# Decoder block on one core: order of the work at the turn from projections to attention

## The edit

SyncE issues the maxima store of group 0 after it has waited for the stores of the projection stage and signalled `released`, instead of before. TensorE transposes the maxima of group 0 ahead of all score rows of group 1, instead of after four units of them. GpSimd waits for `released` after split 0 instead of after split 1, and handles two weight pieces (`EARLY`) before split 1 and two after it, ahead of the first causal mask. The remaining 24 pieces take three batches of the loop instead of four for 28.

```diff
@@ project_programs, sync @@
             for k in range(2):
                 stores(B - 2 + k, k)
-            behind["maxima"]()
 
             for k in range(2):
                 sp.wait_ge(v_out[k], 16)
@@ attend_programs @@
-        SPLIT_BATCHES = -(-len(splits) // (KVH * TT // 2))
+        EARLY = 2
+        SPLIT_BATCHES = -(-(len(splits) - 2 * EARLY) // (KVH * TT // 2))
@@ attend_programs, sync @@
-            front({"constants": constants, "first batch": first_batch, "maxima": lambda: maxima(0, 0)})
+            front({"constants": constants, "first batch": first_batch})
+            maxima(0, 0)
             load_queries(1, 1, 0)
             batch(0, 0, True, True, True)
@@ attend_programs, gpsimd @@
             split(0)
-            split(1)
             pool.wait_ge(released, 1)
             pool.sem_inc(released, -1)
+            weights(EARLY)
+            split(1)
+            weights(EARLY)
             for b in range(SPLIT_BATCHES):
                 batch(True, 1)
             with pool.Fori(SPLIT_BATCHES, B - 1):
@@ attend_programs, tensor @@
             front({"rows": first_rows})
-
-            for unit in range(AB):
-                score_rows(0, 1, unit)
             maxima(psS[0], 0)
             pe.wait_ge(exp_done, 1)
             pe.sem_inc(exp_done, -1)
-            for unit in range(AB, len(AUNITS)):
+            for unit in range(len(AUNITS)):
                 score_rows(0, 1, unit)
             pe.wait_ge(minus_set, 1)
             pe.sem_inc(minus_set, -1)
```

## The program it belongs to

```python
def _L0_attn_ref(x, Wqa, Wqb, Wkva, Wkvb, Wout, bout):
    q = (x @ Wqa @ Wqb).reshape(b, s, H, D)            # H = 16 heads, D = 16
    kv = (x @ Wkva @ Wkvb).reshape(b, s, KVH, D, 2)    # KVH = 4
    q, k = _rope(q), _rope(kv[..., 0])
    v = kv[..., 1]
    ...
    scores = jnp.einsum('bqhd,bkhd->bhqk', q, k) * scale
    scores = jnp.where(causal, -jnp.inf, scores)
    w = jax.nn.softmax(scores, axis=-1)
    out = jnp.einsum('bhqk,bkhd->bqhd', w, v).reshape(b, s, E)
    return out @ Wout + bout

x = x + _L0_attn_ref(_layernorm(x), ...)
x = x + _L0_xattn_ref(_layernorm(x), ctx_1024, ctx_1024, ...)
x = x + _L0_ffn_ref(_layernorm(x), ...)
```

## Baseline

| what | us |
|---|---|
| median of three runs | 1197.71 |
| lowest, highest run | 1190.44, 1198.07 |
| the profiled execution: own time | 1197.71 |
| the profiled execution: span | 1195.9 |
| busy in the span: PE / DVE | 1026.5 / 796.6 |
| busy in the span: ACT / POOL | 651.0 / 368.4 |

### Its profile

One profiled execution on the slowest core, in us unless ns is written; L12 is line 12 of the kernel. 1 busy time (PEld: TensorE's weight loads), 2 busy tenths in 40 slices (PEclk: granted clock), 3 DMA queues, 4 the chain that ended last, 5 costly groups with the idle time before them and its releaser, 6 DMA issues. The chain is left out here.

```text
span 1195.9 us, 23496 instructions
## 1 busy us (share of the span) xinstructions
PE 1026.5 (86%) x7133; PEld 764.8 (64%) x7133; DVE 796.6 (67%) x1737; ACT 651.0 (54%) x1155; POOL 368.4 (31%) x516
## 2 busy tenths in 40 slices
PE   3777688999999964886698999999999999998997
PEld 1444344444444424775587878788797887877986
DVE  5888886787878715865565666577565675658454
ACT  1333346777777754453446474654746547455554
POOL 0333347887343421011312221321213212221120
PEclk9777769999999996897889999999999999999999
DMA  3233544444333103367411102120121101010001
GB/s 101 84 107 107 158 135 143 147 138 122 100 102 90 38 37 135 146 250 266 163 73 53 41 32 71 70 68 13 59 71 70 59 11 70 18 71 1 20 1 36
DMA packets 56597, 103.93 MB, mean 87 GB/s; under 512 B 10256, under 2 KB 36368, under 8 KB 52432
## 3 DMA queue, kind: packets, MB, share of 16 engines
q1 hardware_dynamic: 53728, 96.29, 24.3%
q0 software_dynamic: 1920, 6.03, 1.7%
q10 hardware_dynamic: 880, 0.74, 0.2%
HBM read 63.05 MB, written 39.58 MB: 86 GB/s over the span
## 5 line engine op out<-in xcount | busy, mean ns | idle before, releaser
L817 ACT ACTIVATE p_probs<-p_psS 128x512 f32<-128x512 f32 (+1 forms) x352 | 179.6, 557 | 67.3 <-ACTq L816 66.6
L718 DVE CUSTOM_DVE_ANT_0 p_psA<-p_psA,p_mask 128x512 f32<-128x512 f32 (+1 forms) x256 | 155.1, 647 | 56.8 <-DVEq L716 55.2
L1906 DVE TENSOR_TENSOR p_hl<-p_h,p_hh 128x512 fp32r<-128x512 f32 x128 | 100.7, 789 | 120.9 <-DVEq L1905 120.2
L1723 ACT ACTIVATE p_h<-p_psG,w_columns 128x512 f32<-128x512 f32 x128 | 88.2, 689 | 128.4 <-ACTq L1722 127.6
L848 PE MATMUL p_psA<-p_ks,p_qs 96*128 96x512 bf16 (+3 forms) x512 | 141.8, 313 | 13.2 <-PEq L846 12.0
L867 PE MATMUL p_psS<-p_qs,p_ks 99*128 99x256 bf16 (+3 forms) x512 | 129.4, 305 | 18.3 <-PEq L892 15.0
L2188 PE MATMUL p_psY<-p_n,p_hh 128*128 128x256 f32 x512 | 106.7, 291 | 8.3 <-PEq L2179 4.7
L737 POOL TENSOR_SCALAR_AFFINE_SELECT p_probs<-p_probs 128x512 f32<-128x512 f32 x128 | 80.6, 636 | 92.0 <-POOLq L736 89.9
L2188 PEld LDWEIGHTS p_psY<-p_n,p_hh 128*128 128x128 f32 x512 | 86.1, 196 | 16.3 <-issue 15.1
L867 PEld LDWEIGHTS p_psS<-p_qs,p_ks 99*128 99x128 bf16 x512 | 44.4, 98 | 75.2 <-issue 56.5
L1724 ACT ACTIVATE p_hh<-p_psG,w_columns 128x512 fp32r<-128x512 f32 x128 | 87.5, 683 | 0.0
(11 more groups left out here) (260 smaller groups left out, 2753.0 us busy)
## 6 DMA issues: line engine op xcount, KB each, us to landing
p_n<-n_parts SPq DMA_DIRECT2D x16, 1024.0 KB, 6.0
p_qs<-q_parts SPq DMA_DIRECT2D x192, 64.0 KB, 2.2
o_sums<-p_o SPq DMA_DIRECT2D x32, 256.0 KB, 2.1
n_parts<-p_nh SPq DMA_DIRECT2D x8, 1024.0 KB, 3.9
n_parts<-p_nl SPq DMA_DIRECT2D x8, 1024.0 KB, 6.8
q_parts<-p_part SPq DMA_DIRECT2D x48, 128.0 KB
p_x<-in_x_dram SPq DMA_DIRECT2D x8, 512.0 KB, 4.4
p_o<-o_sums SPq DMA_DIRECT2D x16, 256.0 KB
```

Source lines behind the costliest of these rows:

```text
L718: nc.vector.tensor_tensor_reduce(out=bank[:, 0:w], in0=bank[:, 0:w], in1=mask[:, S - w:S], scale=1.0, scalar=MASKED, op0=ALU.add, op1=ALU.max,
L817: nc.scalar.activation(probs[:, g % 2, at:at + n * w], psS[place(s, turn) % SB][:, 0:n * w], ACT.Exp, scale=SCALE).then_inc(exp_done, 1)
L1723: nc.scalar.activation(h[:, s, :], psG[s][:, :], ACT.Gelu, bias=bias[:, m:m + 1])
L1906: nc.vector.tensor_tensor(hl[:, s, :], h[:, s, :], hh[:, s, :].bitcast(F32), ALU.subtract).then_inc(h_parts, 1)
```

## Expected

The prediction took a chain, not an engine's load, to set the start of the attention loop. Its terms were +2.1 +1.5 -0.4 = +3.2 us; it predicted 1200.5 us, range 1193 to 1206 us.

## Timing with the edit

The edit cost 0.62% of the run time.

| what | before | after |
|---|---|---|
| median, us | 1195.78 (12 runs) | 1203.29 (12 runs) |
| lowest to highest, us | 1189.71 to 1202.2 | 1198.09 to 1206.95 |
| ratio, 95% interval | | 1.0062 [1.0039, 1.0085] |
| profiled execution: own time / span, us | 1197.71 / 1195.9 | 1200.01 / 1198.2 |

The kernel became slower by 0.62%, about 7.5 us by the medians. The forecast was +2.8 us on the three runs known then (1197.71 to 1200.5), and 1203.29 lies in its range; the direction held, the size was under half. The three runs had a median 1.9 us above that of all twelve, which brought the forecast nearer to the measured time than its +2.8 us alone would have.

What follows compares the result with a forecast made beforehand.

Steps and rivals of the forecast that it cites:

- The pieces as 1.5 us: Turn into the attention loop: GpSimd's weight pieces, 5 us ahead of the first causal mask, add 1.5 us after loop slack.
- two groups of loop slack take some of it: First attention groups: GpSimd, busy about 0.8 of the loop, absorbs some of the 5 us ahead of the mask, leaving 1.5.
- The store as +2.1 us: Turn to the attention loop: maxima store moves from 154.50 to about 159.1, lands near 161.2, first columns start 2.1 us later.
- the median landing of query loads: Way of the late maxima store: estimated at 2.2 us, the median landing of a similar load (q_parts).
- The earlier transposition gains nothing: TensorE at the turn: transposing group 0's maxima earlier gains nothing, as the split itself ends just before 153.70.
- -0.4 us from fewer pieces in the loop: GpSimd's loop: four pieces less, two groups at 8.72 against 8.51 us, return 0.4 us.
- The way to the other side: At the turn: store lands at once on the emptied queue, denser TensorE work brings full clock sooner; then about 1194 us.

## Review

### Why the prediction was right in direction and short in size

**The main cause.** The change puts four weight pieces on GpSimd in front of the first causal masks. Times are again counted from split 0, GpSimd's first cast of the row maxima of group 0. The first mask comes 19.5 us after split 0 instead of 11.0 us, and TensorE then waits for the mask of the next key tiles (1.73 us) and for splits. With these pieces moved alone, and the store and the transposition left as they were, the kernel took 1202.05 us against 1195.27, a ratio of 1.0066 [1.0038, 1.0094], as much as the full change within the intervals (1.0062 [1.0039, 1.0085]). With all of the change but the pieces it took 1.0026 [1.0009, 1.0044]. With the last two pieces, the ones between split 1 and the first mask, back in the loop it took 1.0041 [1.0024, 1.0057]. The late store is the second cause, with about 3.3 us when it is alone. All three kernels with the first mask at 19.5 us or later have medians of 1202.05 us or more; the four changed ones with it at 15.2 us or earlier lie at 1196.20 to 1198.53 us.

**The pieces as 1.5 us, "two groups of loop slack take some of it".** This is the step that failed: the term was mis-sized. The prediction counted 5 us of GpSimd's work in front of the first mask. By its own prices (0.62 + 1.27 + 0.56 us a piece) that is the second pair alone, 4.9 us; the two selectors, an issue and a cast each, were named but not counted. From the end of split 1 (163.75) to the first mask (169.98) it was 6.2 us, and the first mask came 8.5 us later than before. The prediction then let slack of GpSimd take 3.5 of its 5 us. But in the first groups GpSimd has two pieces per group as well and is busy some 0.8 of the time (49.0 of the 60 us from 180 to 240 us before), and its masks and splits are what TensorE's next steps wait for: the backlog was passed on as waits. At the fifth maxima store the kernel with the pieces alone was 6.3 us behind, where it should have been 1.5; at the sixth store it was still 3.1 us behind, as TensorE then waited 0.9 us for the fifth store and not 3.2. The prediction also left out that a piece waits for its own load: the second selector's load was issued at 157.62 and its cast ran at 161.83, which held split 1 until 162.39, 2.0 us after VectorE had its maxima ready (160.35).

**The store as +2.1 us.** The mechanism was right, the size was off: the columns came 4.3 us later than before. The prediction had the store go out about 6.9 us after split 0, and in the full change it did at 7.1 us. Its way was taken as 2.2 us from the median landing of query loads. With the store late and nothing else changed that was nearly right: the columns started 2.4 us behind the issue (160.52 to 162.91). In the full change they started 4.2 us behind it (157.53 to 161.72), and GpSimd issued its load of a selector, 256 KB, 0.09 us behind the store. With the selectors ahead and no second pair it was 4.0 us, and with no pieces in front 2.4 us. (In the kernel before it was 4.6 us, 154.50 to 159.15, behind the stores of the projection stage.) So the 1.8 us more come with the weight load beside the store, an effect of the pieces on the store that the prediction left out; that the two transfers share the DMA engines is the likely reason, not tested by itself. The store alone cost more than forecast for another reason: there it went out 8.1 us after split 0. The kernel then took 1.0043 [1.0023, 1.0062], about 3.3 us. The Trainium skill, page "DMA: Bandwidth & Descriptors", section "Anatomy of one DMA — SWDGE (gpsimd) path", fits a transfer on GpSimd's path as about 2.0 us plus bytes over 436 GB/s; for the 256 KB of a selector that is an estimate of 2.6 us. This trace has 4.2 us from the issue to the cast that waits for it (157.62 to 161.83), and the measured value decides.

**The terms added up.** The prediction summed the two, +2.1 and +1.5, and with -0.4 its sum was +3.2 us, while its 1200.5 us is +2.8; why the two differ it doesn't say. The two costs aren't additive: alone they took +3.3 and +6.8 us, together, with the transposition, +7.5. With the store put back early in the full change the columns came 2.7 us sooner and the time didn't fall (ratio 1.0093 [1.0056, 1.0130]), as GpSimd's first mask stood where it was. TensorE waits for the later of two chains.

**The earlier transposition gains nothing.** Right. Alone it delayed the columns by 2.2 us through VectorE's idle time, but the fifth maxima store came at 41.4 us against 41.3, and the ratio 1.0019 [0.9997, 1.0042] can't be told from 1 (its upper end is +5 us).

**-0.4 us from fewer pieces in the loop.** Right in sign: from the sixth to the last maxima store it was 224.01 us before and 223.78 after, 0.2 us less, in one trace of each. So the shorter loop can't pay for the start.

**The way to the other side.** This was that the store lands at once on an emptied queue, and that denser work of TensorE brings the full clock sooner. Neither half came about: the store didn't land at once, and the full granted clock wasn't reached sooner. From 166 to 168 us it was still 0.50 (1.2 GHz), and 1.00 from 170 to 172 us, 20 us after split 0; before, it was reached near 168 us, 16 us after split 0. Ahead of the columns TensorE had now idled for 2.41 us on the store.

**What stays open.** The traces show the kernel after 7.1 us behind at the fifth maxima store, 4.7 us at the sixth and 4.5 us at the last, and the medians 7.5 us. Between the fifth and the sixth store the kernel before lost time to a longer wait and to a drop of the granted clock. Whether most of its executions lose this, or only the profiled one, isn't shown, so the agreement of 7.1 with 7.5 may be chance. Over all 125 runs with a recorded clock, a fit with one slope shows a kernel's time falling by about 0.6 us for each 0.001 of mean granted clock. The full change has a median clock of 0.934, before 0.937; at equal clock the fit leaves about 6.0 us of the 7.5 (1201.2 against 1195.2). Whether the lower clock is only the waits at the turn counted over, or drops later in the loop that the change makes more frequent, these traces don't settle: they show such drops in kernels of both kinds.

### What to carry to other kernels

Slack of an engine, read as a share over a loop, isn't there at its entry: four weight pieces put ahead of the first hand-over cost 6.8 us here when moved alone, while the loop with four pieces less was 0.2 us shorter. Where one operation issues the load that the next waits for, count the way of the load, issue to use, and look at what else is issued beside it: here a weight load issued with a small store went with a way of 4.2 us instead of 2.4. And delays on two chains that meet are compared, not added; a part that costs 3 us alone may be worth nothing to undo while the other stands.

### What the runs showed of the hardware

The granted clock of TensorE was at its full level in each trace from 172 us to 434 us or later but for short drops to 0.50 (1.2 GHz). With the pieces moved alone there were two, in the windows from 250 to 260 and from 430 to 440 us (columns: window, its length, PE, PEld, DVE, ACT and POOL busy with instructions, granted clock, DMA share, GB/s):

```profile
250.00:260.00 10.00, 8.41 (x64) 3.32 (x62) 5.71 (x17) 5.61 (x11) 6.41 (x14) 0.83 0.33 106
430.00:440.00 10.00, 8.02 (x58) 2.58 (x61) 0.00 (x0) 6.49 (x15) 2.61 (x5) 0.83 0.08 29
```

At the first, two maxima stores lay 10.7 us apart, where the same two were 8.6 us apart in the trace of before; a wait of TensorE of 1.48 us that ended at 252.29 us, where before had 0.33, is part of the 2.1 us. The Trainium skill, page "TensorE: Matmul & The Clock Gate", section "Part 1: The HAM clock gate", has a clock that goes to 1.2 GHz when TensorE has been idle. The trace of before agrees in that its clock fell right behind a wait of 3.2 us that ended at 197.42 us; the trace after, with a wait of 2.13 us that ended at 202.03 us, stayed at 1.00. Of the eight traces, the four whose wait for the fifth store was 2.7 to 3.2 us had a drop behind it and the four with 0.8 to 2.5 us had none, but the drop at 254 us came behind one of 1.48 us, so the length of the wait alone doesn't tell it.

The rest of the program adds a spread of its own. From the last maxima store to the end the eight traces took 763.9 to 769.6 us, in stages behind the ones that the change reorders; before took 767.8 us and after 767.4. A pair of single profiles can so hide most of a difference of 7.5 us.
